# Issuing the output projection's first weight loads ahead of the FFN weight prefetch

## What was changed

In both attention layers `emit_outproj_all` is now emitted ahead of GpSimd's waits for the end of attention and of the load of the first FFN block. The counts that GpSimd waits for are noted before that call, so that they still are those of attention's end. In GpSimd's order all 8 projection loads now stand ahead of the FFN block; its wait on g16 now covers the projection loads on that semaphore, and the first projection loads no longer wait for the FFN block.

```diff
@@ attention a, after the loop over the query quarters; attention b alike
-            p.wait(nc.gpsimd, "te")
-            p.wait(nc.gpsimd, "dve")
-            p.wait(nc.gpsimd, "act")
-            p.wait(nc.gpsimd, "s16")
+            pre_te, pre_dve = p.cnt["te"], p.cnt["dve"]
+            pre_act, pre_s16 = p.cnt["act"], p.cnt["s16"]
+            emit_outproj_all(BIG1, fco_h, OA_FCO, b_fco, od, os16, kv_te)
+            p.wait(nc.gpsimd, "te", pre_te)
+            p.wait(nc.gpsimd, "dve", pre_dve)
+            p.wait(nc.gpsimd, "act", pre_act)
+            p.wait(nc.gpsimd, "s16", pre_s16)
             p.wait(nc.gpsimd, "g16")
             w1pre = ("g16", p.inc(nc.gpsimd.dma_start(
                 POOL[:, OF_W1:OF_W1 + 4096], w1_h[0]), "g16", 16))
-            emit_outproj_all(BIG1, fco_h, OA_FCO, b_fco, od, os16, kv_te)
+
             p.barrier()
```

More of the change, by code:

```diff
@@ L1010, in build @@
                                              flush_tail=(qq == 3))
[L1011 to L1014, removed]
+            pre_te, pre_dve = p.cnt["te"], p.cnt["dve"]
+            pre_act, pre_s16 = p.cnt["act"], p.cnt["s16"]
+            emit_outproj_all(BIG1, wproj_h, OB_WPROJ, b_proj, od, os16, kvb_te)
+            p.wait(nc.gpsimd, "te", pre_te)
+            p.wait(nc.gpsimd, "dve", pre_dve)
+            p.wait(nc.gpsimd, "act", pre_act)
+            p.wait(nc.gpsimd, "s16", pre_s16)
             p.wait(nc.gpsimd, "g16")
@@ L1017, in build @@
                 POOL[:, OF_W1:OF_W1 + 4096], w1_h[0]), "g16", 16))
-            emit_outproj_all(BIG1, wproj_h, OB_WPROJ, b_proj, od, os16, kvb_te)
             p.barrier()
```

## The computation

```python
x = x + attn_a(layernorm(x))   # low-rank q, k, v, 16 heads of 64, out @ fco_w + fco_b
x = x + ffn(layernorm(x))      # gelu(x @ w1 + b1) @ w2 + b2, 1024 -> 4096 -> 1024
x = x + attn_b(layernorm(x))   # x @ w_qkv, 16 heads of 64, out @ w_proj + b_proj
x = x + ffn(layernorm(x))      # the same FFN weights again

def attn(q, k, v):             # the core of both attention layers
    attn = jax.nn.softmax(jnp.einsum("bihd,bjhd->bhij", q, k) / scale, axis=-1)
    return jnp.einsum("bhij,bjhd->bihd", attn, v)
```

## Where the time went without the edit

| what | before |
|---|---|
| median of 3 runs | 3411.52 us (3378.85 to 3596.7) |
| profiled execution, its own time | 3382.98 us |
| span of its slowest core | 3381.4 us |
| spans of the 8 cores | 3349.7 to 3381.4 us |
| granted clock of the cores, mean | 0.895 to 0.901 |
| PE busy | 2630.9 us (78%) |
| ACT busy | 1613.9 us (48%) |
| DVE busy | 1115.3 us (33%) |
| software DMA queue (all weight loads) | 97.53 MB |
| chain that ended last | PE 57%, ACT 16%, DVE 12%, DMA 8%, issue 6% |

### One profiled run, no edit

How to read it: one execution, slowest core, us unless ns; L and a number is a source line. 1 busy time by engine, 2 the same in 40 slices (tenths; PEclk the granted TensorE clock), 3 DMA queues, 4 the chain that set the end, 5 groups by cost and what they waited for, 6 DMA issues and landing times.

```text
span 3381.4 us, 33880 instructions; the slowest of 8 cores (3349.7 to 3381.4 us)
## 1 busy us (share of the span) xinstructions
PE 2630.9 (78%) x10664; PEld 916.3 (27%) x10664; DVE 1115.3 (33%) x1554; ACT 1613.9 (48%) x1816; POOL 65.3 (2%) x122
## 2 busy tenths in 40 slices
PE   5557878687856699998847778787878674999999
PEld 1111222122212243343313322222222121334344
DVE  4543444354433021210253334454354422112110
ACT  2248989798920303212212349894889601220311
POOL 0000000000000000000000000000000000000000
PEclk8657999799987899999968889998999886999999
DMA  3000000000014715224011110001000017532532
GB/s 113 0 1 1 5 4 4 2 5 4 4 31 68 127 27 100 50 50 75 1 19 19 19 26 4 4 5 21 4 4 4 17 26 124 97 78 63 103 72 50
DMA packets 36262, 121.00 MB, mean 36 GB/s; under 512 B 7936, under 2 KB 12032, under 8 KB 26880
## 3 DMA queue, kind: packets, MB, share of 16 engines
q0 software_dynamic: 20832, 97.53, 17.1%
q1 hardware_dynamic: 12384, 12.93, 1.3%
q10 hardware_dynamic: 2880, 8.39, 0.7%
HBM read 203.50 MB, written 8.39 MB: 63 GB/s over the span
## 4 chain that ended last, share of the span: by engine, by line
PE 57%; ACT 16%; DVE 12%; DMA 8%; issue 6%; another core or an unknown queue 1%; DVEq 0%; ACTq 0%; SPq 0%; POOLq 0%; POOL 0%
ACT POOL L469 13%; PE PS_A L717 6%; DMA POOL<-w_h 5%; PE PS_B L717 5%; PE PS_A L408 5%; PE PS_A L744 3%; PE PS_E L744 3%; PE PS_B L744 3%; PE PS_D L744 3%; PE PS_C L484 3%; PE PS_D L484 3%; DVE SCR L139 3%; DVE sstat L139 3%; PE PS_C L488 2%; PE PS_E L488 2%
## 5 line engine op out<-in xcount | busy, mean ns | idle before, releaser
L469 ACT ACTIVATE POOL<-PS_A,ebias 128x1024 bf16<-128x1024 f32 x512 | 570.4, 1114 | 102.5 <-PE PS_C L488 38.0
L469 ACT ACTIVATE POOL<-PS_B,ebias 128x1024 bf16<-128x1024 f32 x512 | 570.4, 1114 | 20.9 <-PE PS_C L488 8.6
L143 ACT ACTIVATE BIG<-PS_A,bcols 128x512 bf16<-128x512 f32 x144 | 98.9, 687 | 615.0 <-PE PS_A L717 601.0
L717 PE MATMUL PS_A<-BIG,POOL 128*128 128x512 bf16 x1024 | 267.2, 408 | 146.0 <-DMA POOL<-w_h 98.6
L408 PE MATMUL PS_A<-BIG,POOL 64*128 64x512 bf16 x512 | 196.0, 383 | 100.9 <-ACT POOL L469 99.5
L717 PE MATMUL PS_B<-BIG,POOL 128*128 128x512 bf16 x1024 | 254.0, 393 | 0.0
L143 ACT ACTIVATE POOL<-X 128x512 bf16<-128x512 f32 x128 | 80.6, 629 | 350.8 <-DVE X L139 231.6
L408 PE MATMUL PS_B<-BIG,POOL 64*128 64x512 bf16 x512 | 196.2, 383 | 59.8 <-ACT POOL L469 57.4
L139 DVE RECIPROCAL PF<-SCR 33x512 f32<-33x512 f32 x64 | 214.1, 3345 | 69.5 <-DMA SCR<-PF 69.5
L484 PE MATMUL PS_C<-POOL 128*65 128x512 bf16 x512 | 212.9, 416 | 30.4 <-DVE SCR L139 30.4
L139 DVE SCALAR_TENSOR_TENSOR X<-PS_A,bcols,X 128x512 f32<-128x512 f32 x48 | 36.0, 751 | 584.6 <-PE PS_A L744 431.6
(11 more groups left out here) (150 smaller groups left out, 3157.9 us busy)
## 6 DMA issues: line engine op xcount, KB each, us to landing
POOL<-w_h POOLq DMA_DIRECT2D x64, 1024.0 KB, 8.8
POOL<-w_h POOLq DMA_DIRECT2D x2, 8192.0 KB, 57.3
X<-xT SPq DMA_DIRECT2D x4, 1024.0 KB, 22.1
X<-xT ACTq DMA_DIRECT2D x4, 1024.0 KB, 25.2
BIG<-POOL SPq DMA_DIRECT2D x64, 64.0 KB, 1.9
POOL<-wqkv_kv POOLq DMA_DIRECT2D x16, 256.0 KB, 4.3
POOL<-wqkv_q POOLq DMA_DIRECT2D x16, 256.0 KB, 3.5
yT<-X SPq DMA_DIRECT2D x16, 256.0 KB, 2.3
```

The source lines that it names most:

```text
L143: return p.inc(getattr(nc.scalar, name)(*a, **k), "act", 1)
L469: nc.scalar.activation(psb, PSx[:, :], AF.Exp, bias=ebias[:, c:c + 1], scale=0.125),
L717: tt = nc.tensor.matmul(PSx[:, ucoff:ucoff + 512], wg[:, dc * 512 + j * 128: dc * 512 + j * 128 + 128], BIG2[:, hoff(dc):hoff(dc) + 512], ...
```

## On the chip

Run time went down by 1.0%.

| | before | after |
|---|---|---|
| time, ratio to before (95% interval) | 1 | 0.9895 (0.9859 to 0.9931) |
| median of 10 runs each | 3388.28 us | 3379.3 us |
| lowest run | 3377.29 us | 3348.71 us |
| profiled execution | 3382.98 us | 3349.24 us |
| span of its slowest core | 3381.4 us | 3347.6 us |

The changed kernel is faster by 1.05%, about 35 us, with an interval of 23 to 48 us. The lowest runs are 28.6 us apart. In some executions of either kernel TensorE is granted a lower clock on one die or on both, which lengthens them by some per cent and pulls the medians together; so the ratio is taken from the executions without that.

A forecast was written before the change was run, and what follows sets the result against it. TensorE's wait for FFN and then projection weights at each projection's start was taken as the bound; giving back 14.6 and 12.6 us from 3383 makes 3356, put at 3362 us because other executions run up to 1% higher, range 3335 to 3402.

The forecast's parts named there:

- Both loads leave the path: Attention's end to first projection matmul: FFN and projection weight loads no longer waited for, giving back 14.6 and 12.6 us.
- The early loads find their buffers free long before: First projection loads in each layer: they wait only for the K/V stage's end, hundreds of microseconds earlier.
- The FFN block stays hidden in its new place: Near the projection's end: over 20 us before the barrier opens for an FFN load of 10, so no added time.
- Everything behind the barrier moves forward: Behind the barrier: 8 MB load, next FFN block and TensorE's wait for it keep their order and move forward together.
- The low clock at the projection's start stays: Projection start: matmuls 0.43 us apart for some 4 us, then 0.215, expected to stay as before.
- The slower end that was named: Both projections: spacing stays 0.43 us throughout, adding some 53 us twice, near 3460 us; chance 0.02 of slower by over 2%.
- The time: Whole kernel: 3362 us predicted, range 3335 to 3402, with chance 0.91 of lying within 2%.
- the sum of 3356: Whole kernel: the profiled execution's 3383 us less the 27 us given back, before placing the time a little above.
- The size of the gain: Starts of both output projections: 14.6 us and 12.6 us given back, 27 us in all.

## Afterwards

### Why the prediction was right

The cause of the gain: at the start of each output projection TensorE no longer waits for a 1 MB load of the FFN's first weights and the 256 KB load of its own first weights behind it. Its wait there fell from 18.6 to 3.8 us in the first attention layer (a) and from 16.6 to 3.9 in the second (b), 27.5 us in all. With the change in one layer alone the core spans (the median span of the cores with a granted clock of 0.892 or more) fell by 12.4 and by 12.3 us, and with both, run beside the second of these, by 23.3 (19.8 to 27.2).

- Both loads leave the path, 14.6 and 12.6 us: right. In the two profiles the stretch from the last landing of attention's results to the first projection matmul went from 14.9 to 0.14 us and from 12.9 to 0.14. The start took 0.14 us behind that landing where 0.35 had been put, 0.2 us more gained in each layer.
- The early loads find their buffers free long before: right. They were issued at 255.73 us, for matmuls at 963.
- The FFN block stays hidden in its new place: right. It landed 12 us before the barrier opened, and the stretch from the last projection load to the 8 MB load behind the barrier was 24.2 us before and after. With the block back at attention's end, and only the first two projection loads ahead of it, the gain was the same, 24.3 us (22.5 to 27.2).
- Everything behind the barrier moves forward: right for the most part. Of the 27.5 us of waits the core spans gave back 23 to 24 (their intervals end at 27.2), so by that measure some 4 us were lost on the way, and where is not shown. Single waits moved with no bearing on the cause: TensorE's wait for the second block of FFN weights in the first FFN was 25.5 us before and 29.5 after on the profiled core, and on the other seven cores it rose on three (by 1.1 to 4.2 us) and fell on four (by 0.6 to 4.7).
- The low clock at the projection's start stays: right. In the two profiles the spacing of matmuls was 0.43 us, and not 0.215, for the first 3.8 us before and 4.7 us after in attention a, and for 5.9 and 5.1 us in attention b. What was not foreseen is that it falls back to 0.43 once or twice later in the projection, for 2 to 5.5 us at a time, before as after. The windows of the stretch ahead of the projection and of its start show the granted clock (columns: window and its length, busy us and instructions of PE, PEld, DVE, ACT and POOL, granted clock, DMA share, GB/s), before:

```profile
962.00:978.50 16.50, 0.03 (x1) 0.06 (x2) 0.00 (x0) 0.00 (x0) 1.59 (x3) 0.50 0.57 95
978.50:984.00 5.50, 5.50 (x17) 2.12 (x18) 0.00 (x0) 0.00 (x0) 0.00 (x0) 0.64 0.08 14
```

and after:

```profile
959.30:963.00 3.70, 0.00 (x0) 0.01 (x1) 1.36 (x2) 0.00 (x0) 0.00 (x0) 0.50 0.07 18
963.00:968.50 5.50, 5.48 (x15) 2.04 (x16) 0.00 (x0) 0.00 (x0) 0.00 (x0) 0.56 0.00 0
```

  The clock stood at 0.50, its lower level (1.2 GHz), in the idle stretch, whether that lasted 16 us or 4, and the spacing fell to 0.215 after 3.8 and 4.7 us of matmuls. The slower end that was named, the low level through both projections (near 3460 us), did not come. A small part of it may have: over all cores of the profiles, the projections that start without the old wait took 83.1 us from first to last matmul on the mean (64 of them, in the kernels whose loads are early), those behind it 82.0 (32, in the kernel before and the unchanged layers). With single ones between 79 and 86 us, that is a hint at where some 2 of the missing 4 us went, and no more.
- The time: 3362 us was put down, and the median of ten was 3379.3. Neither half of the ten executions lay at the forecast: five took 3348.7 to 3353.0, a little under the sum of 3356, and five 3405.6 or more, and the median falls between the two groups. That it lies inside the stated range is in part luck: with one more execution in the upper group it would have come out above 3402.
- The size of the gain: 27 us predicted. Measured were 35 (23 to 48) and, in a second measurement, about 28 (15 to 41) by the ratios of the slowest core, and 23.3 (19.8 to 27.2) by core spans. So the size is right to within what these runs resolve, and rather under 27 than over it: the change in attention a alone gave 12.4 us (10.4 to 14.5), where its wait fell by 14.8. The 34 us between the slowest cores of the two profiled executions hold 27.5 us of these waits; the other 6 lie spread over the span (0.7 us by the end of attention a, where nothing was changed, 2.7 more by the end of attention b, 2.9 behind it). They are the spread of single cores: the mean of the eight cores fell by 22.3 us.

How much each part of the move is worth was measured too. With the projection loads ahead of the FFN block but held back until attention's end, TensorE waited 9.5 and 8.2 us and the core spans fell by 20.8 us; with the old order, but the FFN block on a semaphore of its own, so that the projection loads were issued 0.55 us behind it, TensorE still waited 16.3 and 14.4 us and the core spans fell by 4.9. So it is the transfer in front that costs, by far most of it, and not the wait on the shared semaphore.

### What to carry to other kernels

In a queue that one engine issues in program order, put the load that is waited for first ahead of the big prefetch; here that order was worth some 9 us at each place, and issuing the small load early, as soon as its buffer was free, some 5 more. Taking only the semaphore wait away left the small load behind 1 MB in the same queue and gave 2 us. The prefetch cost nothing at its later place because 23 us lay between its issue and the barrier and it needed 12; look for that slack before moving it. It needn't be moved that far: issued at attention's end as before, but behind the first two small loads, it gave the same (24.3 us by core spans).

### What the runs showed of the hardware that was not expected

- A 256 KB load issued 0.55 us behind a 1 MB load in the same queue landed 1.3 us after it, where one issued after that landing took 3.4 us: most of a small load's time was overlapped by the one in front, but it did not overtake it.
- The same 1 MB load took 10.1 and 8.0 us (attention a and b) when issued at the end of attention, and 11.6 and 9.0 us when issued 0.7 us behind a projection load, which itself took 6.0 and 4.7 us instead of the 3.4 to 4.2 of those issued alone. Over all eight cores the 1 MB load took 7.9 to 10.5 us in the old place and 8.0 to 12.0 in the new one. The Trainium skill's page "DMA: Bandwidth & Descriptors", section "Anatomy of one DMA — SWDGE (gpsimd) path", gives 2.0 us plus the bytes at 436 GB/s, from which I get an estimate of 4.4 us for the 1 MB of bf16 that is written, and of 6.8 us for the 2 MB of f32 that is read. The runs show more than either, and the measurement decides. Whether the conversion or the seven other cores' loads at the same time make the rest, no run here shows.
- Whether the FFN load behind the barrier changes its length with how closely the eight cores reach it was not tried; TensorE's wait behind it in the first FFN varied from 21.8 to 29.5 us between the cores of the two profiles.
